# V kept as f32 words, router rows centred once, and a new slot table in an attention pipeline

### Which function is being tuned?

```python
# x: (16, 112, 256), ctx: (16, 375, 192); 16 heads of 16; 8 experts, top 2
def reference(x, ctx, mask, g_xattn, g_ffn, ...):
    x = x + tanh(g_xattn[0]) * xattn(layernorm(x), ctx, mask, Wq, Wk, Wv, Wo)
    x = x + tanh(g_ffn[0]) * ffn(layernorm(x), router_w, gate_w, gate_b, up_w, up_b, down_w, down_b)
    return x

def xattn(x, context, mask, Wq, Wk, Wv, Wo):
    q, k, v = heads(x @ Wq), heads(context @ Wk), heads(context @ Wv)
    scores = where(mask, einsum('bhid,bhjd->bhij', q, k) * hd ** -0.5, max_neg)
    return merge(einsum('bhij,bhjd->bhid', softmax(scores), v)) @ Wo

def ffn(x, router_w, ...):
    probs = softmax(x @ router_w.T)            # 8 experts, top 2 kept and renormalised
    h = silu(g) * u                            # for each expert
    return einsum('ne,ned->nd', probs, einsum('nef,efd->ned', h, down_w) + down_b)
```

### What does the change do?

VS becomes f32: ScalarE writes V into it straight from PSUM, GpSimd writes the rest after taking away the upper half, and the rest of that; TensorE reads the upper halves of the words as bf16 (`VT`). Two copies on ScalarE and two buffers go. The router's rows are centred once ahead of the steps, so that VectorE no longer centres the rows of each batch; ScalarE's copy for the mean feeds the transpose, and its scale is undone in the next copy. The variance is taken with the mean as bias. Of the 12 low parts of a step, GpSimd does seven instead of six, and other ones; some slots move. Raw weights share memory with kL.

```diff
-        VS = sb("VS", [JP, NB, JT, HEADS, VW], BF16)
+        VS = sb("VS", [JP, NB, JT, HEADS, VW], F32)
-        vf = sb("vf", [JP, NB, JT, DIM], F32)
+        VT = VS[:].rearrange("p u t h w -> p (u t h w)").bitcast(BF16).rearrange(
+            "p (u t h w two) -> p u t h w two", u=NB, t=JT, h=HEADS, two=2)[:, :, :, :, :, 1]
...
-        POOL = [k for k in (1, 2, 3, 5, 6, 8) if k < SB]
+        POOL = [k for k in (1, 2, 4, 5, 6, 9, 10) if k < SB]
...
-        ST, AG, XC, XT, LG, RT = 5, 14, 7, 11, 12, 13
-
-        V1, VR, V2, LV = 3, 3, 6, 6
+        ST, AG, XT, LG, RT = 6, 13, 11, 12, 14
+
+        VR, LV = 2, 8
         SQ = 4
-        MT, OT, OP, CT = 8, 9, 12, 10
+        MT, OT, OP, CT = 9, 9, 12, 9
...
 # values, last_values (GpSimd)
-                    pool.wait_ge(a_V1, b + 1)
-                    wait(pool, g_V, b)
-                    pool.tensor_tensor(head(vr), vf[:, u].rearrange("p t (h d) -> p t h d", d=HD), part(0), ALU.subtract).then_inc(g_r, 1)
+                    pool.wait_ge(a_V, b + 1)
+                    pool.tensor_tensor(VS[:, u, :, :, HD:2 * HD], VS[:, u, :, :, 0:HD], VT[:, u, :, :, 0:HD], ALU.subtract
+                                       ).then_inc(g_r, 1)
...
-                    pool.wait_ge(a_V2, b + 1)
-                    pool.tensor_tensor(part(2), head(vr), part(1), ALU.subtract).then_inc(g_V, 1)
+                    pool.wait_ge(g_r, b + 1)
+                    pool.tensor_tensor(VS[:, u, :, :, 2 * HD:3 * HD], VS[:, u, :, :, HD:2 * HD], VT[:, u, :, :, HD:2 * HD],
+                                       ALU.subtract).then_inc(g_V, 1)
...
 # values_out (ScalarE)
-                    act.activation(vf[:, u].rearrange("p t n -> p (t n)"), misc[0:JP, 0:JT * DIM], ACT.Copy
+                    wait(act, p_PV, PAIRS * (b - NB + 1))
+                    act.activation(VS[:, u, :, :, 0:HD].rearrange("p t h d -> p (t h) d"),
+                                   misc[0:JP, 0:JT * DIM].rearrange("p (m d) -> p m d", d=HD), ACT.Copy
                                    ).then_inc(a_V, 1)
...
 # sums (TensorE)
-                                               VS[:, u, t, hd, :], start=(part == 0 and t == 0),
+                                               VT[:, u, t, hd, :], start=(part == 0 and t == 0),
...
-                def center(i, c):
-
-                    b, h, u = at(i, c - 4)
-                    dve.wait_ge(a_mean, b + 1)
-                    dve.tensor_scalar(xc[:], X[:, bass.ds(b, 1), :].rearrange("i o d -> i (o d)"),
-                                      mv2[:, bass.ds(b, 1), 0:1].rearrange("i o d -> i (o d)"), None,
-                                      ALU.subtract).then_inc(v_xc, 1)
...
 # ahead of the steps (VectorE)
+                dve.wait_ge(i_rw, 16)
+                dve.tensor_reduce(mx[0:E, 0:1], rw[:], AX.X, ALU.add).then_inc(v_rs, 1)
+                dve.wait_ge(v_rs, 1)
+                dve.scalar_tensor_tensor(out=rw[:], in0=mx[0:E, 0:1].to_broadcast([E, DIM]), scalar=-1.0 / DIM,
+                                         in1=rw[:], op0=ALU.mult, op1=ALU.add).then_inc(v_rm, 1)
```

More of the change, by code:

```diff
@@ L120, in attention @@
         first = lambda name, shape, dt: early.enter_context(nc.sbuf_tensor(name, shape, dt))
-        Wf = {k: first(f"w{k}_f", [p, 2, DIM], F32) for k, (_, p) in shapes.items()}
+        Wf = {k: f32(kL[0:shapes[k][1], n, :, 0:DIM]) for n, k in enumerate("kvo")}
+        Wf["q"] = first("wq_f", [128, 2, DIM], F32)
         mask_sb = first("mask_sb", [B, M], U8)
@@ L139, in attention @@
             "p (u e i two) -> p u e i two", u=UN, e=2, two=2)[:, :, :, :, 1]
-        vr = sb("vr", [JP, JT, DIM], F32)
         osum = sb("osum", [N, HEADS, HD], F32)
@@ L166, in attention @@
         p_rw, v_rw, i_rw, i_sq, a_sq = (sem(n) for n in ("pe_rw", "dve_rw", "router_in", "squares_in", "act_squares"))
-        a_mean, a_var, v_xc, p_xc, a_xc, p_lg, v_lg = (sem(n) for n in (
-            "act_mean2", "act_variance2", "dve_xc", "pe_xcT", "act_xcT", "pe_routed", "dve_routed"))
+        a_mean, a_var, v_rs, v_rm, p_xc, a_xc, p_lg, v_lg = (sem(n) for n in (
+            "act_mean2", "act_variance2", "dve_router_sum", "dve_router_mid", "pe_xcT", "act_xcT", "pe_routed", "dve_routed"))
         each = lambda name: [sem(f"{name}{u}") for u in range(NB)]
@@ L175, in attention @@
         p_ST, p_PV, p_OT, p_Wo = (sem(n) for n in ("pe_scoresT", "pe_pv", "pe_oT", "pe_wo"))
-        a_T, a_K, a_V, a_V1, a_V2, a_E, a_O = (sem(n) for n in ("act_ctxT", "act_k", "act_v", "act_v1", "act_v2", "act_exp", "act_oT"))
+        a_T, a_K, a_V, a_E, a_O = (sem(n) for n in ("act_ctxT", "act_k", "act_v", "act_exp", "act_oT"))
         v_T, v_K, v_L, v_max, v_nm = (sem(n) for n in ("dve_ctxT", "dve_k", "dve_plow", "dve_max", "dve_negmax"))
@@ L368, in values @@
                     b, h, u = at(i, c - 1)
-                    part = lambda k: VS[:, u, :, :, HD * k:HD * (k + 1)]
-                    head = lambda t: t[:].rearrange("p t (h d) -> p t h d", d=HD)
-                    pool.wait_ge(a_V1, b + 1)
-                    wait(pool, g_V, b)
-                    pool.tensor_tensor(head(vr), vf[:, u].rearrange("p t (h d) -> p t h d", d=HD), part(0), ALU.subtract).then_inc(g_r, 1)
+                    pool.wait_ge(a_V, b + 1)
+                    pool.tensor_tensor(VS[:, u, :, :, HD:2 * HD], VS[:, u, :, :, 0:HD], VT[:, u, :, :, 0:HD], ALU.subtract
+                                       ).then_inc(g_r, 1)
                 def last_values(i, c):
                     b, h, u = at(i, c - 1)
-                    part = lambda k: VS[:, u, :, :, HD * k:HD * (k + 1)]
-                    head = lambda t: t[:].rearrange("p t (h d) -> p t h d", d=HD)
-                    pool.wait_ge(a_V2, b + 1)
-                    pool.tensor_tensor(part(2), head(vr), part(1), ALU.subtract).then_inc(g_V, 1)
+                    pool.wait_ge(g_r, b + 1)
+                    pool.tensor_tensor(VS[:, u, :, :, 2 * HD:3 * HD], VS[:, u, :, :, HD:2 * HD], VT[:, u, :, :, HD:2 * HD],
+                                       ALU.subtract).then_inc(g_V, 1)
                 pool.memset(tg[:], 1.0).then_inc(s_one, 1)
@@ L437, in values_out @@
                     act.wait_ge(p_V, JT * b + JT)
-                    wait(act, g_r, b - NB + 1)
-                    act.activation(vf[:, u].rearrange("p t n -> p (t n)"), misc[0:JP, 0:JT * DIM], ACT.Copy
+                    wait(act, p_PV, PAIRS * (b - NB + 1))
+                    act.activation(VS[:, u, :, :, 0:HD].rearrange("p t h d -> p (t h) d"),
+                                   misc[0:JP, 0:JT * DIM].rearrange("p (m d) -> p m d", d=HD), ACT.Copy
                                    ).then_inc(a_V, 1)
@@ L446, in row_means @@
                     wait(act, a_var, b)
+                    if isinstance(b, int) and b == 0:
+                        act.wait_ge(s_qw[2], 64)
                     act.activation(xc[:], X[:, bass.ds(b, 1), :].rearrange("i o d -> i (o d)"), ACT.Copy,
-                                   scale=1.0 / DIM, accum_out=mv2[:, bass.ds(b, 1), 0:1].rearrange("i o d -> i (o d)")
+                                   scale=-1.0 / DIM, accum_out=mv2[:, bass.ds(b, 1), 0:1].rearrange("i o d -> i (o d)")
                                    ).then_inc(a_mean, 1)
@@ L454, in variances @@
                     act.wait_ge(p_xc, b + 1)
-                    act.activation(xc[:], xc[:], ACT.Square, scale=DIM ** -0.5,
+                    act.wait_ge(a_mean, b + 1)
+                    act.activation(xc[:], X[:, bass.ds(b, 1), :].rearrange("i o d -> i (o d)"), ACT.Square,
+                                   bias=mv2[:, bass.ds(b, 1), 0:1].rearrange("i o d -> i (o d)"),
                                    accum_out=mv2[:, bass.ds(b, 1), 1:2].rearrange("i o d -> i (o d)")
@@ L466, in slots @@
                             wait(act, p_lg, b)
-                            act.activation(xcT[:], psS[1][:, 0:2 * N].rearrange("p (c i) -> p c i", c=2), ACT.Copy
-                                           ).then_inc(a_xc, 1)
+                            act.activation(xcT[:], psS[1][:, 0:2 * N].rearrange("p (c i) -> p c i", c=2), ACT.Copy,
+                                           scale=-float(DIM)).then_inc(a_xc, 1)
                         if k == AG and live(i, c, 4):
                             variances(i, c)
[L471 to L475, removed]
                         if k == SQ and squared(i, c) is not None:
@@ L498, in slots @@
                                            ACT.Exp).then_inc(a_E, 1)
[L499 to L504, removed]
                         if k == KP[-1] and live(i, c, 0):
@@ L667, in center_T @@
                     b, h, u = at(i, c - 4)
-                    pe.wait_ge(v_xc, b + 1)
+                    pe.wait_ge(a_mean, b + 1)
                     wait(pe, v_lg, b)
@@ L751, in _ @@
                 turn(0)
-                pe.wait_ge(i_rw, 16)
+                pe.wait_ge(v_rm, 1)
                 for k in range(2):
@@ L823, in key_low @@
```

(13 more changed lines are left out.)

### Where does the old version spend its time?

The page is one execution under the profiler, slowest core; times in us unless marked ns, Lnnn a source line. Parts: engine busy times, 40 slices in busy tenths (PEclk is TensorE's granted clock), DMA queues, the critical chain, the costliest instruction groups (busy, mean ns, idle before and its releaser), DMA issues. The chain is left out here.

```text
span 585.9 us, 15126 instructions
## 1 busy us (share of the span) xinstructions
PE 487.2 (83%) x4723; PEld 436.4 (74%) x4724; DVE 427.8 (73%) x902; ACT 340.6 (58%) x638; POOL 290.4 (50%) x252
## 2 busy tenths in 40 slices
PE   2988989999999999999989721699999999999920
PEld 2867888888888888888877621488889999999920
DVE  4865888999989989899999668488776555555410
ACT  4652557667667657766656591668665555554510
POOL 5092664545654555654456422506466756554440
PEclk9985999999999999999998955689999999999985
DMA  8565676665466465545331186748643434333333
GB/s 203 154 164 116 157 180 161 177 169 124 94 184 162 92 175 140 149 100 146 79 82 58 55 294 193 234 148 226 180 80 65 71 66 63 54 63 54 37 37 125
DMA packets 69022, 74.88 MB, mean 128 GB/s; under 512 B 28744, under 2 KB 57248, under 8 KB 68784
## 3 DMA queue, kind: packets, MB, share of 16 engines
q1 hardware_dynamic: 60912, 63.23, 40.3%
q0 software_dynamic: 8064, 11.06, 11.7%
HBM read 42.51 MB, written 14.98 MB: 98 GB/s over the span
## 5 line engine op out<-in xcount | busy, mean ns | idle before, releaser
L363 POOL TENSOR_TENSOR PL<-PT 125x448 f16<-125x448 f32 x96 | 100.5, 1049 | 131.5 <-ACT PT L496 131.5
L496 ACT ACTIVATE PT<-bank 125x448 f32<-125x448 f32 x192 | 104.0, 545 | 82.2 <-PE bank L633 81.3
L790 DVE TENSOR_REDUCE mx<-bank 112x1 f32<-112x375 f32 x256 | 130.7, 542 | 26.3 <-PE bank L615 24.5
L1248 POOL DMA_INDIRECT acc_scr<-ys,slot_row x42 | 67.0, 1595 | 82.6 <-ACT ys L1313 73.6
L615 PE MATMUL bank<-KS,QS 97*112 97x376 f32 x256 | 91.7, 380 | 12.5 <-DVE mx L790 11.5
L633 PE MATMUL bank<-QS,KS 98*125 98x256 f32 x384 | 82.9, 300 | 2.0 <-DMA QS<-nm 0.9
L1540 DVE SCALAR_TENSOR_TENSOR hf<-bank,ub,sg 128x256 f32<-128x256 f32 x84 | 38.5, 482 | 50.7 <-ACT sg L1290 50.6
L1378 PE MATMUL bank<-xH,GH 128*128 128x256 f16 x336 | 65.9, 278 | 6.4 <-issue 2.4
L633 PEld LDWEIGHTS bank<-QS,KS 98*125 98x125 f32 x384 | 65.9, 191 | 3.3 <-DMA QS<-nm 1.3
L1378 PE MATMUL bank<-xH,GL 128*128 128x256 f16 x336 | 65.7, 278 | 0.0
L1378 PE MATMUL bank<-xL,GH 128*128 128x256 f16 x336 | 65.6, 278 | 0.0
(11 more groups left out here) (215 smaller groups left out, 1083.7 us busy)
## 6 DMA issues: line engine op xcount, KB each, us to landing
KS<-kH SPq DMA_DIRECT2D x128, 94.0 KB, 2.2
KS<-kL SPq DMA_DIRECT2D x64, 94.0 KB, 2.2
QS<-q_scr SPq DMA_DIRECT2D x96, 56.0 KB
ctx_sb<-in_ctx SPq DMA_DIRECT2D x16, 281.2 KB
wsq<-in_L_ffn_gate_w SPq DMA_DIRECT2D x8, 512.0 KB, 3.9
wsq<-in_L_ffn_up_w SPq DMA_DIRECT2D x8, 512.0 KB, 4.6
w_raw<-in_L_ffn_gate_w SPq DMA_DIRECT2D x8, 512.0 KB, 4.5
w_raw<-in_L_ffn_up_w SPq DMA_DIRECT2D x8, 512.0 KB, 3.9
```

The costliest lines, as they stand in the source:

```text
L363: pool.tensor_tensor(PL[:, 2 * k:2 * k + 2, :, 0:N], PT[:, 2 * k:2 * k + 2, :, 0:N], PH[:, 2 * k:2 * k + 2, :, 0:N], ALU.subtract).then_in ...
L496: act.activation(PT[:, 2 * k:2 * k + 2, :, 0:N].rearrange("p a e i -> p (a e) i"), psST[k % 2][0:JP].rearrange("p (a i) -> p a i", i=NI)[: ...
L790: dve.tensor_reduce(mx[:, hd:hd + 1], psS[hd % 2][0:N, 0:M], AX.X, ALU.max).then_inc(v_max, 1)
L1248: pool.indirect_dma_start(acc_scr, bass.IndirectOffsetOnAxis(ap=slot[:, TH * t + k:TH * t + k + 1].bitcast(U32), axis=0), ys[:, u, k, :], ...
```

### How fast was the old version?

| | |
|---|---|
| median of 3 runs | 587.91 us (587.44 to 588.06) |
| the profiled execution | 587.68 us, span 585.9 us |
| PE (TensorE) busy in the span | 487.2 us, 83% |
| DVE (VectorE) busy | 427.8 us, 73% |
| ACT (ScalarE) busy | 340.6 us, 58% |
| POOL (GpSimd) busy | 290.4 us, 50% |

### What did the forecast say?

VectorE and TensorE, handing score banks back and forth, were taken to bound the attention steps. Two thirds of 22 us off VectorE, 14.5 us, less 0.5 for the router rows, gave 574 us, between 566 and 582.

### Faster or slower?

Faster: a run takes 2.3% less time than it did.

The changed kernel takes 575.01 us (median of four runs, 571.78 to 575.30) against 587.98 us for the kernel before (587.44 to 588.46): a ratio of 0.9765, 95% interval 0.9735 to 0.9796. That is 13 us less, and 1 us from the forecast of 574 us.

What follows compares the result with a forecast made beforehand.

Steps and rivals of the forecast that it cites:

- the two savings in the sum: Attention steps, off VectorE: centring of the new rows, 0.82 us a step, and one low part, 0.62 us.
- What bounds the steps: Attention steps: VectorE and TensorE hand score banks back and forth; TensorE is held by VectorE 1.5 us a step.
- the cap named: Attention steps: TensorE's own work, 55.20 of 60 us, caps the gain at 1.4 us a step.
- The sum: Sixteen attention steps: two thirds of 22 us off VectorE gives 14.5 us gained, less 0.5, so 574 us.
- The transpose of the maxima: Attention steps: moving this transpose one slot back should shave some of the wait ahead of it; no size given.
- V as f32 words: Attention steps: the two copies of V that ScalarE loses are off the path; exponentials may come a little earlier.
- GpSimd off the path: Attention steps: with one more low part of 1.05 us, GpSimd at about 9.8 + 1.05 of 17.8 us stays off the path.
- the way named to a slower kernel: Attention steps: three GpSimd low parts in a row come too late, holding TensorE about 0.4 us a step: 594 us.
- The router rows ahead of the steps: Ahead of the attention steps: one chain of two short operations for the router rows costs an estimated 0.5 us.

### Why was the prediction right, and where a step of it missed?

The time was right: 574 us was forecast, 575.01 us came, 13 us less than before. That the two lie so close is in part luck: the two savings in the sum were priced too high, and moves of slots that had no term in it made up for that. The main cause is that TensorE stands less behind VectorE in the sixteen attention steps. Over six steps at full clock TensorE does the same 1,124 instructions, busy 99.70 us before and 99.30 us after, and the steps take 107.15 and 101.64 us, 17.86 and 16.94 us each. TensorE's idle time fell from 7.45 to 2.34 us, as VectorE's busy time fell from 96.98 to 91.03 us. Of these 5.1 us, 2.2 lie ahead of the scores, which wait for the row maxima (3.5 us before, 1.3 after), and 1.9 ahead of the transpose of the maxima (1.9 us before, none after).

- *What bounds the steps.* The prediction held that VectorE and TensorE hand the score banks back and forth, so that time off VectorE can be used, up to TensorE's own work. That held: TensorE is now busy 99.30 of 101.64 us, and the cap named, 1.4 us a step, is not passed by the 0.92 us won. The size of the wait was misread, though. The 1.5 us a step in which TensorE was said to be held came from the waits of its weight loads, which overlap its matmuls; before the change TensorE itself was idle 7.45 / 6 = 1.24 us a step in all, 0.6 us of it ahead of the scores.
- *The sum.* It took two thirds of 1.4 us a step of VectorE's time, from the centring and one low part, and got 14.5 us. The total is near, but these terms were mis-sized by a factor of nearly two. (The 0.82 us of the centring also set twelve of them against 11.25 steps; one a step is 0.77 us.) With the centring put back alone a step is 0.25 us longer, with one low part put back 0.23 us: together 0.48 us a step, 7.7 us in 16 steps, not 14.5. With the centring alone taken out of the kernel before, a step is 0.22 us shorter. The mean of 0.77 us of a centring was no measure of its work, which is 0.34 us: the rest was waiting behind GpSimd. In the kernel before, one that began at 102.17 us, during a low part of GpSimd's, ended at 102.94 us, 0.15 us behind that low part. And with the centring gone VectorE waits elsewhere: taken out alone, it left VectorE's low parts at 684 ns in the mean, 616 before, and VectorE's busy time only 0.22 us a step lower.
- *The transpose of the maxima.* Moving it a slot back was expected to "shave some of the wait" and got no term in the sum. It is worth more than either of the two terms: with it and the next context's transpose put back a step is 0.34 us longer, 5.4 us in 16 steps, of which 0.32 us is seen as TensorE waiting for the last maximum.
- *V as f32 words.* ScalarE's copies were called off the path. That held: with V back in three parts and both copies on ScalarE, but GpSimd's operations on V in the change's slots, a step is 16.92 us and the kernel 575.68 us, as the change. With these operations in the old slots, a step is 17.29 us. So the slots of GpSimd's operations on V are worth 0.37 us a step, and they had no term either.
- *GpSimd off the path.* This step was wrong as an argument. GpSimd is busy only 56.79 of 101.64 us, and TensorE waits for its low parts 1.5 us in the whole run, so the way named to a slower kernel, low parts too late for the sums, didn't come. But GpSimd acts through VectorE, some of whose instructions stand while GpSimd works. With GpSimd's old six low parts in the changed kernel the division of the outputs took 0.93 us in the mean instead of 0.29, and the kernel 615.15 us; with GpSimd's second operation on V then moved from slot 8 to slot 6, 577.51 us. The way to a slower kernel was there, through the layout of slots, and the forecast had priced another at 594 us.
- *The router rows ahead of the steps.* Their chain of two operations was estimated to cost 0.5 us. No run isolates it, and no cost of it is seen: the first maxima are negated at 51.09 us instead of 53.21, with a granted clock of 0.75 instead of 0.64 from 33 to 60 us.

What stays open: how the 0.92 us a step divide. Undone one at a time, the centring, the low part, the two transposes and the slots of V's operations (these in the kernel with V in three parts) come to 0.25 + 0.23 + 0.34 + 0.37 = 1.19 us, so they overlap, and no run shows how. With the centring or the low part put back alone, TensorE's idle time in six steps hardly rises (2.65 and 2.51 us, from 2.34), while its busy time, of the same 1,124 instructions, rises from 99.30 to 100.47 and 100.52 us; so most of what these two cost is not seen as idle time of TensorE, and their path was not followed further. The total times of the experiments also hold some us of lost clock outside the six steps, which differ from run to run, so the parts are priced by the step and not by the total.

### What carries over to other kernels?

Price work taken off an engine by its shortest instances, not by the mean, and ask what the longer ones stood behind: here 0.34 of a mean of 0.77 us was work. When two engines can block each other, an idle share of one proves nothing: lay their slots beside each other, and look for instructions whose duration varies though their shape doesn't. And look at the wait in front of each single hand-over, as moving two transposes by a slot was worth more here (0.34 us a step) than either piece of work taken off VectorE (0.25 and 0.23).

### What did the runs show of the hardware?

Three kinds of VectorE's instructions stood while GpSimd worked: its low parts and the division of the outputs, which have both inputs in SBUF, and the centring, which goes from SBUF to SBUF. With the centring put back on VectorE, one that began 0.01 us behind GpSimd's operation on V took 1.60 us instead of 0.34 and ended 0.14 us behind it; with GpSimd's old six low parts, the division took 1.56 us instead of 0.29. It goes the other way too: GpSimd's low part, of 929 ns at the least, takes up to 1,363 ns in the changed kernel. Two that read PSUM kept their time there: the row maxima took 530 to 551 ns in all 256 instances, and the low part of K (`kL`), with one input in PSUM and one in SBUF, 928 to 933 ns in all 16. The Trainium skill, in "SBUF — State Buffer", section "Who interferes with whom", says that a port pair is shared by the two engines as an exclusive lock, which the one that comes first holds for its whole instruction, and that a `tensor_tensor` with both inputs in SBUF, and a `tensor_scalar` that can run in a two-port mode, contend for it. The traces agree that one stands for the other, with the durations just given. Which of two comes first is not read from the recorded starts alone: in the kernel before, a low part of GpSimd's recorded at 206.78 us took 1.47 us, while VectorE's, recorded 0.06 us later, took its usual 0.62.

What was not expected either is how dear a short stand of TensorE can be. With GpSimd's old six low parts it was busy 1.47 and 1.35 us in two stretches of 2 us, and its granted clock then fell from 1.00 to 0.50 (1.2 GHz, the lower of its two levels) for nearly 7 us; that step took 21 us, against 18.3 us for those that kept the clock.
